# Splitting the frame load of a convolution into 112 wide rows and three spread rows, with fillers and folding products moved

**Profile.** The page is one execution under the profiler, slowest core; times in us unless marked ns, Lnnn a source line. Parts: engine busy times, 40 slices in busy tenths (PEclk is TensorE's granted clock), DMA queues, the critical chain, the costliest instruction groups (busy, mean ns, idle before and its releaser), DMA issues.

```text
span 159.1 us, 2294 instructions; the slowest of 8 cores (155.8 to 159.1 us)
## 1 busy us (share of the span) xinstructions
PE 146.1 (92%) x782; PEld 91.0 (57%) x782; DVE 93.4 (59%) x237; ACT 79.7 (50%) x172; POOL 37.2 (23%) x84
## 2 busy tenths in 40 slices
PE   6669999999699899899896999999999999999991
PEld 1214445658375666668564567787666665666440
DVE  4032669738877979599574335745646844444641
ACT  3113867514665447566457656984576554333000
POOL 7136001671919013324114720001000000000000
PEclk9999999789999999999999599999999999999999
DMA  5999998000000000000000000000000000001001
GB/s 130 210 264 244 262 235 354 32 0 6 4 0 0 0 6 0 1 1 4 2 0 2 4 0 2 4 0 0 0 2 0 0 0 4 0 0 65 0 0 65
DMA packets 2484, 7.57 MB, mean 48 GB/s; under 512 B 437, under 2 KB 1473, under 8 KB 2217
## 3 DMA queue, kind: packets, MB, share of 16 engines
q1 hardware_dynamic: 2185, 6.86, 15.6%
q10 hardware_dynamic: 288, 0.57, 1.5%
HBM read 6.88 MB, written 0.52 MB: 47 GB/s over the span
## 4 chain that ended last, share of the span: by engine, by line
PE 77%; DVE 8%; DMA 7%; issue 3%; ACT 2%; SPq 1%; DVEq 0%
PE ps L1272 17%; PE ps L1047 9%; PE ps L1011 6%; PE ps L1036 6%; PE ps L1013 6%; DMA frames<-in_frames_dram 6%; PE ps L1012 6%; PE ps L1175 3%; PE ps L1091 3%; DVE neg_max L784 3%; PE ps L1255 2%; PE ps L1124 2%; PE ps L1151 1%; PE ps L1199 1%; PE ps L1178 1%
## 5 line engine op out<-in xcount | busy, mean ns | idle before, releaser
L971 DVE TENSOR_TENSOR act_f<-act_f,ps 128x1008 f32<-128x1008 f32 x16 | 19.3, 1203 | 18.6 <-PE ps L1255 16.3
L1272 PE MATMUL ps<-act_f,w 128*128 128x504 f32 x64 | 29.5, 586 | 0.0
L614 ACT ACTIVATE act_f<-ps,ffn_pack 128x504 f32<-128x504 f32 x32 | 20.5, 684 | 15.1 <-PE ps L1013 15.0
L1047 PE MATMUL ps<-frames,conv_in 120*128 120x504 f32 x32 | 18.8, 740 | 2.9 <-DMA frames<-in_frames_dram 2.3
L1036 PE MATMUL ps<-idle 128*128 128x512 bf16 x54 | 15.8, 438 | 2.2 <-DVE idle L657 1.3
L1272 PEld LDWEIGHTS ps<-act_f,w 128*128 128x128 f32 x64 | 11.9, 189 | 9.9 <-issue 8.9
L784 DVE TENSOR_REDUCE neg_max<-ps 126x2 f32<-126x504 f32 (+1 forms) x24 | 15.2, 676 | 3.2 <-PE ps L1127 2.5
L1011 PE MATMUL ps<-xh,w_hi 128*128 128x504 f32 x32 | 16.2, 508 | 0.0
L1047 PEld LDWEIGHTS ps<-frames,conv_in 120*128 120x128 f32 x32 | 7.0, 234 | 14.0 <-DMA frames<-in_frames_dram 7.3
L508 ACT ACTIVATE p<-ps 126x504 f32<-126x504 f32 x24 | 12.7, 584 | 3.1 <-PE ps L1148 2.3
L673 DVE BATCH_NORM_STATS2 bn<-relu_other 128x6 f32<-128x504 f32 x14 | 9.5, 682 | 6.8 <-ACT relu_other L433 6.7
(11 more groups left out here) (221 smaller groups left out, 246.5 us busy)
## 6 DMA issues: line engine op xcount, KB each, us to landing
frames<-in_frames_dram SPq DMA_DIRECT2D x4, 708.8 KB, 15.6
w_raw<-in_we_dram SPq DMA_DIRECT2D x1, 1024.0 KB, 19.0
w<-in_we_dram SPq DMA_DIRECT2D x1, 1024.0 KB, 20.6
pack<-in_pack_dram ACTq DMA_DIRECT2D x1, 493.0 KB, 8.3
frames<-in_frames_dram SPq DMA_DIRECT2D x2, 236.2 KB, 4.8
frames<-in_frames_dram SPq DMA_DIRECT2D x1, 472.5 KB, 9.2
out_dram<-total SPq DMA_DIRECT2D x1, 252.0 KB, 2.1
out_dram<-total SPq DMA_DIRECT2D x2, 126.0 KB, 2.0
```

The lines of the kernel that those rows point to most:

```text
L614: act.activation(act_f[p][:, half, :], bank(UP + 2 * (n % 2) + half, D, CH), ACT.Gelu, bias=be1[:, 2 * e + half:2 * e + half + 1]).then_in ...
L971: V.tensor_tensor(act_f[p][:, :, :], act_f[p][:, :, :], share, ALU.mult).then_inc(s_weighed, 1)
L1047: mm(bank(c % 4, D, CH), conv_w, chunk(frames, c), start=True, stop=True).then_inc(s_conv, 1)
L1272: last = mm(bank(DOWN[c], D, CH), w2[:, cols], act_f[n % ACTS][:, half, :], start=False, stop=e == EXPERTS - 1 and half == 1)
```

**Starting point.**

| what | value |
|---|---|
| time, median of 3 runs | 160.59 us (160.1 to 160.92) |
| time of the profiled execution | 160.8 us |
| span of that execution, slowest core (core 5) | 159.1 us |
| spans of the 8 cores | 155.8 to 159.1 us |
| busy: TensorE, DVE, ACT, POOL | 146.1, 93.4, 79.7, 37.2 us |
| convolution's matmuls, 32 recorded for 16 chunks | 18.8 us busy |
| frames, chain of waits | 6% of the span is the frames' DMA, 9% the convolution's matmuls |
| frames in 3-chunk parts | 708.8 KB each, four of them |

**Task.**

```python
def _L0_tok_ref(x, W, b, gamma, beta):          # x: (32, 256, 23), W: (128, 115)
    xc = jnp.concatenate([x[:, i:i + T_out, :] for i in range(5)], axis=-1)   # T_out = 252
    h = jax.nn.relu(jnp.einsum('btf,of->bto', xc, W) + b)
    mean = jnp.mean(h, axis=(0, 1))
    var = jnp.mean(jnp.square(h - mean), axis=(0, 1))
    return (h - mean) * jax.lax.rsqrt(var + 1e-5) * gamma + beta
h = _L0_tok_ref(x, ...)
h = h + attention(layernorm(h))                 # 8 heads, causal, low-rank projections, rotary part
h = h + ffn(layernorm(h))                       # 8 experts of width 256, the top 2 weighted
```

**Change tried.** The frames' tile has 115 rows instead of 120. SyncE's queue loads rows 0 to 111 in eight parts of 1, 1, 2, 2, 3, 3, 2 and 2 chunks. Rows 112, 113 and 114 are loaded on ACT's queue, each row as 16 pieces: first the columns of chunks 0 to 3 (three transfers, ahead of the pack), then those of chunks 4 to 15 (three transfers, behind the pack). TensorE waits for the first three before chunk 0 and for the others before chunk 4. It runs 8 fillers instead of 6 ahead of chunk 0, and new ones, 3 ahead of the wait for chunk 1 and 6 ahead of that for chunk 2. The fold's first two products move from chunk 10 to chunk 5, and DVE's copies of them from chunks 11 and 12 to 6 and 7. The fillers behind the fold are 9 instead of 11. ACT takes the square root of the variance ahead of its copy `proj_hi` instead of behind it.

```diff
--- before.py
+++ after.py
@@ -19,6 +19,7 @@
 TILE = T // 2
 K_IN = CTX * D_IN
 K_PAD = 120
+K_USED = CTX * D_IN
 D = 128
 N_TOK = B * T
 CH = 2 * T
@@ -37,16 +38,20 @@
 PROJ_W = 3 * D + 4 * ROT
 STAT_W = D + Q_PROJ + KV_PROJ + 1
 
-FRAME_PARTS = (1, 1, 2, 3, 3, 3, 3)
+FRAME_PARTS = (1, 1, 2, 2, 3, 3, 2, 2)
+ROWS = 112
+REST_PARTS = ((0, 4), (4, 16))
+SPREAD = 16
+FILL = {1: 3, 2: 6}
 RING = 3
-FOLD = 10
+FOLD = 5
 W_PIECES = 8
 UNITS = N_CH * EXPERTS
 ACTS = 8
 WIDE = 256
 GROUPS = ((0, 1), (1, B))
 STATS = ((0, 1), (1, 2), (2, B))
-WARM = (8, 5, 8, 3, 8, 11, 6, 8, 8, 4)
+WARM = (8, 5, 8, 3, 8, 9, 8, 8, 8, 4)
 PREPARED = 10
 
 
@@ -160,7 +165,7 @@
         with ExitStack() as conv_mem:
             def cb(name, shape, dt=F32):
                 return sb(name, shape, dt, conv_mem)
-            frames = cb("frames", [K_PAD, B_ALL * T])
+            frames = cb("frames", [K_USED, B_ALL * T])
             relu_own = cb("relu_own", [D, N_TOK])
             relu_other = [cb(f"relu_other{i}", [D, CH]) for i in range(RING)]
 
@@ -184,7 +189,7 @@
         wq_raw, wk_raw, q_gb, kv_gb = (W[n] for n in ("wq_raw", "wk_raw", "q_gb", "kv_gb"))
         be1, be2, gw1, gb1, gw2 = (F[n] for n in ("be1", "be2", "gw1", "gb1", "gw2"))
         trig, rank = K["trig"], K["rank"]
-        conv_w = conv_in[0:K_PAD, 0:D]
+        conv_w = conv_in[0:K_USED, 0:D]
         conv_bias, gamma, beta = (conv_in[:, D + k:D + k + 1] for k in range(3))
         eye_bf, mask = masks[:, 0, :], masks[:, 1:5, :]
 
@@ -238,6 +243,7 @@
             "s_ct s_ct_out s_bc s_up s_gelu s_down s_weighed s_total s_out0 s_out1 s_wsplit "
             "s_gsplit s_picked s_be2 s_cell s_blank").split())
         s_frames = [sem(f"s_frames{k}") for k in range(len(FRAME_PARTS))]
+        s_rest = [sem(f"s_rest{k}") for k in range(len(REST_PARTS))]
         s_m_dma, s_out = (s_m_dma0, s_m_dma1), (s_out0, s_out1)
 
         def relu_out(c):
@@ -266,7 +272,7 @@
             at = 0
             for n, s_part_in in zip(FRAME_PARTS, s_frames):
                 cols = slice(at * CH, (at + n) * CH)
-                sp.dma_start(frames[:, cols], A["frames"][:, cols]).then_inc(s_part_in, 16)
+                sp.dma_start(frames[0:ROWS, cols], A["frames"][0:ROWS, cols]).then_inc(s_part_in, 16)
                 at += n
             sp.dma_start(pick_raw[:, :, :], A["pick"]).then_inc(s_pick, 16)
             sp.dma_start(token_pack[:, :], A["token_pack"]).then_inc(s_token, 16)
@@ -420,7 +426,17 @@
         @block.scalar
         def _(act):
             act.dma_start(conv_in[:, :], A["conv_in"]).then_inc(s_conv_in, 16)
+            def rest_in(k):
+
+                a, b = REST_PARTS[k]
+                for row in range(ROWS, K_USED):
+                    dst, src = (x[row:row + 1, a * CH:b * CH].rearrange("p (n c) -> p n c", n=SPREAD)
+                                for x in (frames, A["frames"]))
+                    act.dma_start(dst, src).then_inc(s_rest[k], 16)
+
+            rest_in(0)
             act.dma_start(pack[:, :], A["pack"]).then_inc(s_pack, 16)
+            rest_in(1)
 
 
             act.wait_ge(s_cell, 2)
@@ -442,10 +458,10 @@
 
             act.wait_ge(s_fold, 2)
             act.activation(stat_hi[:, :], bank(4, D, STAT_W), ACT.Identity).then_inc(s_fold_hi, 1)
+            act.wait_ge(s_bn, CONV_CH + 1)
+            act.activation(vecs[:, 10:11], vecs[:, 3:4], ACT.Sqrt).then_inc(s_root, 1)
             act.wait_ge(s_fold, 3)
             act.activation(proj_hi[:, :], bank(5, D, PROJ_W), ACT.Identity).then_inc(s_fold_hi, 1)
-            act.wait_ge(s_bn, CONV_CH + 1)
-            act.activation(vecs[:, 10:11], vecs[:, 3:4], ACT.Sqrt).then_inc(s_root, 1)
             act.wait_ge(s_bn, CONV_CH + 2)
             for g in range(len(GROUPS)):
                 act.activation(group(hs_hi, g), group(relu_own, g), ACT.Identity, scale=vecs[:, 8:9],
@@ -1042,7 +1058,11 @@
             first_of = {sum(FRAME_PARTS[:k]): s for k, s in enumerate(s_frames)}
             for c in range(CONV_CH):
                 if c in first_of:
+                    keep_warm(FILL.get(c, 0), M1)
                     pe.wait_ge(first_of[c], 16)
+                for s_part_in, (first, _) in zip(s_rest, REST_PARTS):
+                    if c == first:
+                        pe.wait_ge(s_part_in, 16 * (K_USED - ROWS))
                 wait(pe, s_relu, c - 3)
                 mm(bank(c % 4, D, CH), conv_w, chunk(frames, c), start=True, stop=True).then_inc(s_conv, 1)
                 if c == FOLD:
```

**Forecast.** The prediction took the convolution to be waiting for its frames. A gain of 1.3 us at the convolution's end plus 0.7 us from two fewer fillers made 2.0 us, giving 158.6 us (157.0 to 160.6 us).

**After the run.** The edit cost 2.9% of the run time.

| | before | after |
|---|---|---|
| time, median | 160.35 us (160.1 to 160.92, 4 runs) | 165.3 us (165.08 to 165.9, 4 runs) |
| ratio after to before | | 1.0287 (95% interval 1.025 to 1.0324) |
| profiled execution | 160.8 us | 165.08 us |
| its slowest core's span | 159.1 us (core 5) | 163.3 us (core 1) |

The kernel became 2.9% slower. In some executions the cores of one die run at a lower granted clock and the whole takes some per cent longer; the ratios in this document leave those executions out, while the medians and ranges in microseconds take in all of them.

The account below looks back on a forecast made before the run.

Parts of the forecast that it names:

- The fillers behind the fold: Behind the convolution, eleven fillers outlast the statistics' data; two fewer at 0.36 us save 0.7 us.
- three issues of 0.45 us ahead of the pack: On ACT's queue, they make the pack land some 1.5 us later, so POOL's preparation ends near 16.2 us.
- the sentence on the losing side: Wait at chunk 5 outlasts 17 us, small pieces land late, convolution ends 2 us later: about 161.9 us; slower 0.08.
- the 1.3 us gain that the sum had there: At the convolution's end, a gain taken between the cases of 25.9 and 25.3 us, against 26.1 us before.
- The wait that was predicted: At chunk 5, TensorE waits for POOL's preparation until near 16.2 us, putting the convolution's end at 25.9 or 25.3 us.
- The claim that 120 rows filled the DMA engines unevenly: In the frames' load, some engines have eight rows and some none; evening this lands the last frames 1.5 us earlier.
- The size that the prediction read there: From chunk 4 to 13, frames came at 229 GB/s of 254; about a tenth went to later transfers.

**Why the prediction was wrong.**

The prediction was 158.6 us (157.0 to 160.6 us) and the kernel took 165.3 us, 1.0287 times before. Faster had been given 0.79 and slower 0.08.

**The main cause.** TensorE stood still ahead of chunk 4 until 19.77 us because the three narrow transfers for chunks 4 to 15, the last ones on ACT's queue behind the pack, ended only at 18.70 us, while the wide rows of chunks 4 and 5 had been moved by 10.61 us. Chunk 4 had started at 14.02 us before the change. With these three transfers moved to SyncE's queue, and all else as changed apart from their being cut into real pieces, the kernel took 0.9997 times the time of before (0.9953 to 1.0041), so the whole loss was gone: chunk 4 no longer waited, and the fold (the products behind the convolution) began at 26.86 us instead of 32.38 us. Real pieces alone, with all six transfers still on ACT's queue, had brought nothing (1.032 times before). The pack also landed some 1.5 us sooner in the kernel with the three transfers moved. A late pack is not the cause by itself: with the folding products back at chunk 10, long after the pack was there (its first use is at 14.61 us on core 4, and the products ran at 28.69 us), the kernel stayed at 165.82 us.

**The step that failed: the narrow transfers were priced by their issue alone.** Three rows of the frames, cut from the wide load, went as six narrow transfers on ACT's queue, three ahead of the pack of small matrices and three behind it. The prediction took three issues of 0.45 us ahead of the pack, a landing of the pack 1.5 us later, and nothing at all for the three transfers behind it. The pack was first used at 13.88 us instead of 9.55 us, 4.3 us later, and POOL's preparation ended at 19.06 us, not at 16.2 us. The transfers behind the pack then took from 12.41 to 18.70 us. Their wait ahead of chunk 4 was not a term of the sum. It stood only in the sentence on the losing side, with 2 us at the end of the convolution; instead of the 1.3 us gain that the sum had there, the end moved 6.26 us the other way, and the time that the prediction gave for that case was 161.9 us.

**What a small transfer costs beside a busy queue.** The three packets of 24,192 bytes took 1.6 us each and started 2.4 us apart; those of 8,064 bytes took 0.3 to 0.65 us each and started 1.1 and 1.3 us apart. So besides its own time each waited 0.6 to 0.9 us. Cut into 48 packets of 504 bytes, which take 0.03 us each, the first three transfers took longer than as single packets, 5.5 us against 3.0 us on ACT's queue, and 1.5 us with all six on SyncE's own queue. Here the time in the queue is hardly that of the bytes; what fits is that the pieces waited for SyncE's long rows. The Trainium skill, "DMA: Bandwidth & Descriptors", section "Queues, rings and completion order", says that each DMA engine goes round between the queues it has work for and empties a batch of one queue before it turns to the next; by that rule a transfer with one piece for each engine can wait for a whole batch of the other queue's rows. The spreads of the 504-byte packets agree with it. A row of 6,048 bytes took 0.39 us on average, so a wait of 0.6 to 0.9 us is about two of them, an estimate from these packets; which engine moved which packet is not in the trace, so the turns themselves were argued, not measured. The queue is not all either: the second three, in pieces on SyncE's queue, took 5.2 us while the pack ran on ACT's queue (5.54 to 10.71 us) and 2.8 us when all six were on SyncE's (8.04 to 10.86 us). What took the loss away was that they began at 5.54 us and not at 12.41 us.

**The clock made the wait dearer.** After 3.8 us without a matmul, TensorE was granted 0.57 of its clock from 19.5 to 23.2 us, and chunks 4 and 5 took 3.43 us where chunks 2 and 3 had taken 1.69 us. The prediction had no term for that either. For comparison, at a full granted clock a chunk takes 0.85 us (3.43 us for two at 0.57, 1.69 us for two at 1.00), so this cost 1.7 us.

**The wait that was predicted did not bind.** The prediction let TensorE wait at chunk 5 for the preparation of the early folding products. In the changed kernel chunk 5 came so late (the products behind it began at 23.12 us, and the preparation had ended at 19.06 us) that they ran without a wait, and with the products back at chunk 10 the kernel took 165.82 us, the same. The wait did appear where the other was taken away or the pack came later: 0.28 us with the second narrow transfers on SyncE's queue, 0.81 us with real pieces on ACT's.

**What was right, and what of it did not arrive.** The claim that 120 rows filled the DMA engines unevenly held, and its gain had been put at 1.5 us at the last landing. With the three narrow rows left out the last wide packet ended at 20.50 us instead of 22.47 us, 2.0 us earlier, the fold began at 23.98 us instead of 26.12 us, and the kernel took 0.9857 times the time of before (0.9788 to 0.9927). In the changed kernel itself the last wide packet ended at 24.17 us, 1.7 us later than before, and only with the narrow rows in real pieces at 21.17 us. The Trainium skill, "DMA: Bandwidth & Descriptors", section "Why a DMA increments its semaphore by 16 and not by 1", says that a transfer uses the largest number of DMA engines up to 16 that divides its rows: 15 for 120 rows, 16 for 112, 5 for 115. The trace agrees for all three: beside 120 rows, packets of 8,192 bytes, which belong to the weights loaded later, ran from 9.3 us on; beside 112 rows, with the narrow rows left out, none of the later transfers had a packet before 17.8 us; and 115 rows left a DMA share of 0.33 to 0.42. The size that the prediction read there was too large. It divided 236.2 KB by 1.03 us to 229 GB/s, but these are units of 1,024 bytes, so it is 235 GB/s of 254, a gap of 19 GB/s and not of 25; by their packets the later transfers took 11 GB/s from 10 to 15 us and 19 GB/s from 15 to 20 us.

**The fillers behind the fold** were priced at 0.36 us each, 0.7 us for the two that were dropped. On the slowest cores, before and after, the stretch from the start of the fold to the first product of the statistics fell from 7.65 to 5.60 us. Two fewer fillers are one part of that; the other is that the nine ran at 0.23 us each (2.10 us in all) and the eleven at 0.36 us (3.92 us), since the granted clock on core 5 before had been 0.50 from 30 to 33 us. Without this return the loss would have been 6.3 us on these cores. That the return was this large was luck, as far as these runs show, since the prediction counted two fillers and not a clock: on the six cores of each kernel without such a delay the stretch fell from 6.03 to 5.60 us, 0.43 us, two fillers at 0.22 us, and less than the prediction had.

**What stays open.** With all six narrow transfers on SyncE's queue the kernel took 1.004 times the time of before, not the 158 to 160 us that I expected. The pack and the preparation were early (11.94 us), but two things stood against them. Chunk 0 waited for narrow rows until 7.46 us, and on core 4 it and the fillers behind it ran at about half the pace of core 5, so that chunk 2 began at 14.20 us and not at 11.16 us; the granted clock reads 1.00 on both, so why they differ is open. And behind the fold the slowest cores, 4 and 7, ran at a granted clock of 0.57 and then 0.50 and took 8.55 us to the first product of the statistics, where cores 0 and 1, whose fold began no earlier, took 6.1 us and had spans that were 2.4 and 2.7 us shorter (158.5 and 158.2 us against 160.9 us). Why the clock fell on two cores and not on the others no run shows, nor what the kernel would take without the nine new fillers between chunks 0 and 2.

**What to carry to other kernels.**

Before a small transfer is put on a second queue, look at what stands behind it and what waits for it: beside a queue of long rows, each of these took 1 to 2.4 us of its queue, though its packets took only 0.03 to 1.6 us each. When a row is cut out of a load to even the rest, the load of that row is a new last arrival and needs a term of its own in the sum. And check in the trace that pieces written as separate did go as separate packets.

**What the hardware showed that was not expected.**

- Loading 115 rows instead of 120 (or 112 and three) made the kernel take 177.73 us: the engines moved 127 to 154 GB/s from 6 to 24 us at a share of 0.33 to 0.42, against some 250 GB/s at a share of 1.
- A row cut into 16 adjoining pieces went as one packet of up to 24,192 bytes, which took 1.6 us, about 15 GB/s. With a gap behind each piece the same row went as 16 packets, and for the first three rows that was slower on ACT's queue (5.5 us against 3.0 us).
- With the narrow rows on SyncE's queue the pack landed earlier than before the change: its first use was at 6.74 us, against 9.55 us (6.17 to 7.13 us over the eight cores, against 8.63 to 9.85 us).
- Within one execution the granted clock behind the fold differed between the cores, and the stretch to the first product of the statistics with it: 8.55 us on cores 4 and 7, at 0.57 and 0.50 from 30 to 36 us, and 6.1 us on cores 0 and 1, at 0.91 and 1.00.
